# Router stage between two attention layers: low halves of split keys on TensorE, tie count by one scan

**Profiler page.** One profiled execution on the slowest core, in us unless ns is written; L12 is line 12 of the kernel. 1 busy time (PEld: TensorE's weight loads), 2 busy tenths in 40 slices (PEclk: granted clock), 3 DMA queues, 4 the chain that ended last, 5 costly groups with the idle time before them and its releaser, 6 DMA issues.

```text
span 1003.8 us, 19829 instructions
## 1 busy us (share of the span) xinstructions
PE 898.1 (89%) x7228; PEld 685.1 (68%) x7228; DVE 626.4 (62%) x1317; ACT 437.4 (44%) x946; POOL 304.1 (30%) x311
## 2 busy tenths in 40 slices
PE   2997799999997978999999967799999996699996
PEld 1764687878876747878888844587878874366664
DVE  3455577878854594545545465566777764678872
ACT  0442466666664561111111112466666675345442
POOL 8003466767782260000000004000000001476673
PEclk9998799999998798999999977999999999999998
DMA  9788644444333469121111204345565500000000
GB/s 258 219 238 203 113 93 92 93 93 93 62 106 98 138 214 250 46 67 32 32 32 48 65 3 82 74 85 112 107 117 109 106 27 21 0 11 16 16 10 22
DMA packets 98157, 90.45 MB, mean 90 GB/s; under 512 B 43554, under 2 KB 85410, under 8 KB 97954
## 3 DMA queue, kind: packets, MB, share of 16 engines
q1 hardware_dynamic: 98066, 89.25, 36.6%
HBM read 69.36 MB, written 19.63 MB: 89 GB/s over the span
## 4 chain that ended last, share of the span: by engine, by line
PE 72%; DVE 12%; DMA 5%; POOL 3%; ACT 3%; issue 2%; SPq 2%; DVEq 0%; POOLq 0%; ACTq 0%
PE ps L988 13%; PE ps L805 8%; PE ps L859 8%; PE ps L791 8%; PE ps L994 7%; PE ps L819 7%; PE ps L1062 3%; DMA Qz<-mT 3%; PE ps L709 3%; PE ps L1078 2%; PE ps L868 2%; POOL Pr L645 2%; PE ps L779 2%; PE ps L828 1%; DMA X<-x_in 1%
## 5 line engine op out<-in xcount | busy, mean ns | idle before, releaser
L1444 DVE TENSOR_REDUCE ext<-ps 112x2 f32<-112x750 f32 x256 | 232.6, 933 | 66.5 <-PE ps L791 63.4
L1175 ACT ACTIVATE Pr<-ps 125x448 f32<-125x448 f32 x384 | 199.2, 542 | 88.5 <-PE ps L805 75.0
L805 PE MATMUL ps<-Qz,Kp 98*125 98x224 f16 x768 | 130.7, 265 | 14.0 <-DMA Qz<-mT 11.7
L791 PE MATMUL ps<-Kp,Qz 96*112 96x375 f16 x512 | 122.6, 332 | 5.8 <-DMA Qz<-qscr 4.9
L805 PEld LDWEIGHTS ps<-Qz,Kp 98*125 98x125 f16 x768 | 94.8, 137 | 47.2 <-DMA Qz<-mT 15.9
L859 PE MATMUL ps<-wv,ctx 128*125 128x256 f32 x384 | 120.7, 400 | 1.9 <-DVE xT L1417 1.0
L599 POOL TENSOR_TENSOR X<-X,bo 112x256 f32 x32 | 22.5, 724 | 284.6 <-DVE Pr L1362 233.0
L1585 DVE TENSOR_TENSOR Pr<-Pr,ps 128x336 f32<-128x336 f32 (+2 forms) x86 | 32.7, 381 | 88.9 <-ACT Pr L1257 73.8
L819 PE MATMUL ps<-Pr,Vx 125*32 125x112 f32 x3072 | 86.9, 261 | 0.0
L819 PEld LDWEIGHTS ps<-Pr,Vx 125*32 125x32 f32 x3072 | 71.4, 110 | 14.9 <-ACT Pr L1175 10.3
L1589 DVE SCALAR_TENSOR_TENSOR X<-ps,W,X 112x256 f32<-112x256 f32 x167 | 70.7, 477 | 17.3 <-PE ps L994 17.3
(11 more groups left out here) (176 smaller groups left out, 1417.1 us busy)
## 6 DMA issues: line engine op xcount, KB each, us to landing
ctx<-ctxT SPq DMA_DIRECT2D x56, 375.0 KB, 3.7
Kp<-kscr SPq DMA_DIRECT2D x96, 187.5 KB, 4.8
kscr<-ksp SPq DMA_DIRECT2D x24, 375.0 KB, 4.2
Pr<-wexp SPq DMA_DIRECT2D x20, 384.0 KB, 4.2
Qz<-qscr SPq DMA_DIRECT2D x174, 28.0 KB, 4.1
expert<-wexp SPq DMA_DIRECT2D x12, 384.0 KB, 3.9
Pr<-ctxT SPq DMA_DIRECT2D x8, 375.0 KB, 4.5
kscr<-Pr SPq DMA_DIRECT2D x8, 375.0 KB, 3.9
```

Source lines behind the costliest of these rows:

```text
L791: last = mm(ps[0:S, 2 * (p % 2) + u, 0:M], Qz[0:96, q0 + u * S:q0 + (u + 1) * S], Kp[0:96, k0:k0 + M], start=True, stop=True)
L805: last = mm(ps[0:KC, 4 + k % 2, u * 2 * S:(u + 1) * 2 * S], Kp[0:98, k0:k0 + KC], Qz[0:98, q0:q0 + 2 * S], start=True, stop=True)
L1175: A(Pr[g % 2][0:KC, j, GI * t:GI * t + GI, :].rearrange("r h q -> r (h q)"), ps[0:KC, 4 + k % 2, 0:GI * S], ACT.Exp, scale=scale).then_inc ...
L1444: V.tensor_reduce(ext[0:S, 2 * p:2 * p + 2], ps[0:S, 2 * (p % 2):2 * (p % 2) + 2, 0:M], AX_X, red).then_inc(row_maximum_taken, 1)
```

**Timings so far.**

- median of 3 runs: 1002.08 us (996.93 to 1007.6)
- profiled execution: 1005.61 us, span 1003.8 us
- PE busy: 898.1 us (89%)
- DVE busy: 626.4 us (62%)
- ACT busy: 437.4 us (44%)
- POOL busy: 304.1 us (30%)
- chain that ended last: PE 72%, DVE 12%, DMA 5%, POOL 3%, ACT 3%
- router stage, last attention matmuls to first down projection: about 303 to 379.5 us of the span

**Reference program.**

```python
x = x + xattn_0(layernorm(x), ctx)
# router
scores = softmax(layernorm(x) @ classifier.T)            # 40 experts, 32 of them real
_, topk_idx = top_k(scores + e_score_correction_bias, 6) # ties: lower index first
w_full = zeros.at[rows, topk_idx].add(2.5 * scores[topk_idx])
x = x + sum_e w_full[:, e] * (silu(gate_e) * up_e) @ Wd_e.T  (+ zero experts)
# second attention: keys
k = ctx @ Wk.T + bk
```

**Change tried.** A matrix with -1 on its diagonal, in fp16, is set up once by GpSimd. When ScalarE has evicted a batch's high half, TensorE multiplies that half by the matrix and adds the product to the projection that still stands in PSUM; ScalarE then evicts what is left, the low half, with the same bias instruction. The f32 copy and GpSimd's subtraction go. A PSUM bank is now held from a batch's projection to its low half, so the batches from the ninth on rotate over three pairs of banks.

The order on TensorE changes too: the fourth batch moves ahead of the turns, the fifth to eighth come after the logits of sequences 3, 7, 11 and 15, six follow, then the small matmul of used experts, then the last two. ScalarE's Exp no longer stands behind a key batch. The count of ties, which took six steps of a copy and a shifted add, is one multiply-add scan along the row; a mask that is 0 at the start of each group of 40 and 1 elsewhere restarts it. The experts' first projection now waits for the last low half.

```diff
+ROUTER_KEYS = 8
+KEYS_AFTER = {3: 4, 7: 5, 11: 6, 15: 7}
...
         def keys_bank(n):
-            return 2 * n if n < 4 else 4 + 2 * (n % 2)
+            if n < 4:
+                return 2 * n
+            return 4 + 2 * (n % 2) if n < ROUTER_KEYS else (0, 4, 6)[(n - ROUTER_KEYS) % 3]
...
-            for n in range(B):
-                pool.wait_ge(keys_high_ready, B + n + 2)
-                nc.gpsimd.tensor_tensor(nksp[n % NK][:, :, 1, :], kfull[n % 2], nksp[n % NK][:, :, 0, :],
-                                        ALU.subtract).then_inc(keys_low_ready, 1)
+            pool.wait_ge(values_summed, B)
+            nc.gpsimd.memset(c2, 1.0).then_inc(row_starts_set, 1)
+            pool.wait_ge(row_starts_set, 1)
+            nc.gpsimd.memset(c2[:, :, 0:1], 0.0).then_inc(row_starts_set, 1)
...
+                    elif n < ROUTER_KEYS:
+                        pe.wait_ge(keys_low_ready, B + n)
+                    elif n == ROUTER_KEYS:
+                        pe.wait_ge(experts_xT_copied, B + 2)
                     else:
-                        pe.wait_ge(keys_high_ready, B + n)
+                        pe.wait_ge(keys_low_ready, B + n - 1)
...
+                def cut_next_keys(n):
+
+                    pe.wait_ge(keys_high_ready, B + n + 2)
+                    for m in range(C2):
+                        last = mm(ps[:, keys_bank(n) + m, 0:M], minus16[:, :], nksp[n % NK][:, m, 0, :],
+                                  start=False, stop=True, skip_group_check=True)
+                    last.then_inc(next_keys_cut, 1)
...
                     project_next_keys(1)
+                    cut_next_keys(0)
                 project_out(g0 + B - 1)
...
                     project_next_keys(2)
+                    cut_next_keys(1)
+                    project_next_keys(3)
+                    cut_next_keys(2)
...
                         logits(b)
-                    for n in range(3, B - 1):
+                        if b in KEYS_AFTER:
+                            cut_next_keys(KEYS_AFTER[b] - 1)
+                            project_next_keys(KEYS_AFTER[b])
+                    for n in range(ROUTER_KEYS, B - 2):
                         project_next_keys(n)
+                        cut_next_keys(n - 1)
                     pe.wait_ge(used_by_token, 1)
                     mm(ps[0:1, 2, 0:ER], onecol[0:S, :], used[0:S, :], start=True, stop=True).then_inc(used_by_chunks, 1)
-                    project_next_keys(B - 1)
+                    for n in (B - 2, B - 1):
+                        project_next_keys(n)
+                        cut_next_keys(n - 1)
+                    cut_next_keys(B - 1)
...
+                    pe.wait_ge(keys_low_ready, 2 * B + 1)
                     first_gate_up(0)
-                    pe.wait_ge(keys_high_ready, 2 * B + 1)
...
-                        act.wait_ge(keys_low_ready, B + n)
-                        for m in range(C2):
-                            A(kfull[n % 2][:, m, :], ps[:, keys_bank(n) + m, 0:M], ACT.Identity, bias=bqk[1][:, 2 + m:3 + m])
...
+                    def next_keys_low(n):
+
+                        act.wait_ge(next_keys_cut, n + 1)
+                        for m in range(C2):
+                            last = A(nksp[n % NK][:, m, 1, :], ps[:, keys_bank(n) + m, 0:M], ACT.Identity,
+                                     bias=bqk[1][:, 2 + m:3 + m])
+                        last.then_inc(keys_low_ready, 1)
...
-                    next_keys_high(3)
+                        if b - 1 in KEYS_AFTER:
+                            next_keys_low(KEYS_AFTER[b - 1] - 1)
+                            next_keys_high(KEYS_AFTER[b - 1])
                     act.wait_ge(logits_shifted, 1)
                     A(probs, probs, ACT.Exp).then_inc(router_exps_ready, 1)
...
-                    src, step = eq, 1
-                    while step < ET:
-                        dst = (cu, c2)[(step.bit_length() - 1) % 2]
-                        V.tensor_copy(dst[:, :, 0:step], src[:, :, 0:step])
-                        ch.link(V.tensor_tensor(dst[:, :, step:ET], src[:, :, step:ET], src[:, :, 0:ET - step], ALU.add))
-                        src, step = dst, 2 * step
-                    dst = c2 if src is cu else cu
+                    dve.wait_ge(row_starts_set, 2)
+                    flat = lambda t: t.rearrange("q b e -> q (b e)")
+                    ch.link(V.tensor_tensor_scan(flat(cu), flat(c2), flat(eq), 0.0, ALU.mult, ALU.add))
+                    src, dst = cu, c2
```

More of the change, by code:

```diff
@@ L125, in build @@
         ident16 = sb("ident16", [128, 128], F16)
+        minus16 = sb("minus16", [128, 128], F16)
         wq = [sb(f"wq{l}", [128, C2, D]) for l in (0, 1)]
@@ L189, in build @@
         hT = spare1[:, 3 * FI + D + C2 * R:3 * FI + D + (C2 + 6) * R].rearrange("p (c q) -> p c q", c=6)
-        kfull = [spare1[:, 7 * S + C2 * M * n:7 * S + C2 * M * (n + 1)].rearrange("p (c m) -> p c m", c=C2) for n in (0, 1)]
         at = 7 * S + 2 * C2 * M
@@ L268, in build @@
         keys_ctx_loaded = [sem(f"keys_ctx_loaded{r}") for r in range(NK)]
+        next_keys_cut = sem("next_keys_cut")
         keys_stored = [sem(f"keys_stored{r}") for r in range(NK)]
@@ L274, in build @@
         tokens_routed = sem("tokens_routed")
+        row_starts_set = sem("row_starts_set")
         experts_xT_copied = sem("experts_xT_copied")
@@ L582, in _ @@
                                         pattern=[[-1, 128]], channel_multiplier=1).then_inc(ident_ready, 1)
+            nc.gpsimd.memset(minus16[:, :], 0.0).then_inc(ident_ready, 1)
+            pool.wait_ge(ident_ready, 5)
+            nc.gpsimd.affine_select(out=minus16[:, :], in_=minus16[:, :], compare_op=ALU.not_equal, fill=-1.0, base=0,
+                                    pattern=[[-1, 128]], channel_multiplier=1).then_inc(ident_ready, 1)
             for p in (0, 1):
@@ L696, in _ @@
             mm = nc.tensor.matmul
-            pe.wait_ge(ident_ready, 4)
+            pe.wait_ge(ident_ready, 6)
             pe.sem_inc(keys_projected, 1)
@@ L952, in router_turn @@
                         if b == 0:
-                            pe.wait_ge(keys_high_ready, B + 2)
+                            pe.wait_ge(keys_low_ready, B + 2)
                         pe.wait_ge(experts_xT_copied, b + 1)
@@ L961, in logits @@
                         if b == 0:
-                            pe.wait_ge(keys_high_ready, B + 3)
+                            pe.wait_ge(keys_low_ready, B + 3)
                         pe.wait_ge(experts_xT_copied, b + 3)
@@ L1230, in next_keys_high @@
                         last.then_inc(keys_high_ready, 1)
-                    for n in range(3):
+                    def next_keys_low(n):
[4 more added lines that the diff above has]
+                        last.then_inc(keys_low_ready, 1)
+                    next_keys_high(0)
+                    for n in range(1, 4):
                         next_keys_high(n)
+                        next_keys_low(n - 1)
                     act.wait_ge(weights_quantised, B)
@@ L1238, in _ @@
                           ACT.Copy).then_inc(experts_xT_copied, 1)
-                    next_keys_high(3)
+                        if b - 1 in KEYS_AFTER:
+                            next_keys_low(KEYS_AFTER[b - 1] - 1)
+                            next_keys_high(KEYS_AFTER[b - 1])
                     act.wait_ge(logits_shifted, 1)
                     A(probs, probs, ACT.Exp).then_inc(router_exps_ready, 1)
-                    for n in range(4, B):
+                    next_keys_low(ROUTER_KEYS - 2)
+                    next_keys_high(ROUTER_KEYS - 1)
+                    for n in range(ROUTER_KEYS, B):
                         next_keys_high(n)
+                        next_keys_low(n - 1)
+                    next_keys_low(B - 1)
                     in_rest = load_mask(act)
```

**Forecast.** VectorE's routing was taken to bound the kernel from logits to first gate, with TensorE the limit after the change. Gains of 14.7 us, less 3, plus 1.5, made about 13 us: 989 us forecast, range 982 to 999.

**Outcome.** New time over old: 0.9893, so faster.

The changed kernel takes 991.56 us (median of 4 runs, 990.52 to 992.22) against 1002.21 us: 10.65 us less, a ratio of 0.9893 with a 95% interval of 0.9865 to 0.9922. The range of the prediction holds it, and it is just over 1% faster.

What follows compares the result with a forecast made beforehand.

Steps and rivals of the forecast that it cites:

- The routing shrinks from 33.4 to about 16 us: VectorE's routing behind the logits, 33.4 us (334.43 to 367.80) before, would by itself fall to about 16 us.
- The wait for Exp: In VectorE's routing: Exp, at 340.32, stood behind a key batch at the low clock; about 4 us would go.
- the 0.84 to 1.68 forecast: Tie count in VectorE's routing: one scan costs one to two passes of 0.84 us; 8.5 to 9.3 of 10.1 go.
- passes at 2.25 us: VectorE's routing passes while GpSimd subtracts: 2.25 us instead of 0.84; some 5 us in all would go.
- TensorE takes over, and the first gate comes about 30 us behind the logits: Behind the logits TensorE becomes the limit; first gate after about 30 us instead of 44.7, 14.7 us gained.
- the low end of the estimate: Cutting each key batch behind the logits was put at 0.3 to 0.6 us on TensorE.
- net 3 us lost: Ahead of the logits' end: three batches among the turns cost 10 us, sixteen rounds shrink from 17 to about 10.
- 1 to 2 us spared at the experts: At the experts: a shorter wait ahead of them spares 1 to 2 us at the low clock.
- The sum, 13 us: Whole kernel: 14.7 us gained, 3 lost, 1.5 spared, about 13 us faster.
- The way it could end slower, the clock at 1.2 GHz through all turns: Turns at 1.2 GHz throughout: 14 to 16 us added to the logits, whole about 1004 us; chance of slower 0.05.

**Why the prediction was right, and where its sizes were off.**

**The main cause.** The kernel became 10.65 us faster, and by the traces 6.7 us lie in the router stage, because TensorE no longer waits for VectorE there. Between the first key batch and the experts' first gate TensorE's idle time fell from 13.2 to 5.5 us, with 0.9 us more of work, so the stage took 69.1 us instead of 75.8. Before, TensorE waited 12.1 us for VectorE: 4.9 for the normalised tokens ahead of the turns, where the fourth key batch now runs, and 7.2 for the used experts and the first gate, which stood behind VectorE's routing; the routing, shortened, now hides behind the key batches. After, it waited 5.4 us, all for ScalarE.

No single part did this. With the scan alone in the kernel before, VectorE was done 6 us earlier than TensorE reached the matmul of used experts, and the stage gained 1.5 us. With that matmul moved two batches ahead as well, the stage gained 3.6 us. With the copies put back into the changed kernel that matmul came no later (19.9 us behind the logits in both), since VectorE had waited 4.25 us there, and the time was not told apart (ratio 0.9901 against 0.9893). With GpSimd made busy again the stage was 2.3 us longer and the ratio 0.9944. With three batches moved back behind the logits, over three pairs of banks, the stage was 2.7 us longer, though the ratio of 0.9916 is not told apart. What Exp's new place and the fourth batch in TensorE's gap are worth by themselves was not tried; the waits that they ended, 4.0 us of VectorE's and 4.9 of TensorE's, are read from the traces.

**The routing shrinks from 33.4 to about 16 us: right.** It took 15.8 us. The wait for Exp shrank by 4.0 us, as forecast; the scan took 1.49 us, inside the 0.84 to 1.68 forecast; and passes at 2.25 us, beside GpSimd's subtractions, came back to 0.83.

**TensorE takes over, and the first gate comes about 30 us behind the logits: right in kind, 1.1 us short.** It came after 31.1 us (44.7 before). Six batches with cuts took 2.84 us each, and the cut 0.32 us, the low end of the estimate.

**The price ahead of the logits' end, "net 3 us lost": the term that was mis-sized.** The prediction set three more key batches among the turns, at 3.5 us each, against rounds of a turn and logits that would shrink from 17 to 10 us because the clock would mostly stay at 2.4 GHz. The price was 6.9 us: 37.9 us from the first key batch to the last logits, against 31.0. The clock did stay up in most rounds, but the dip that was left had no price in the sum, and it caught a key batch. TensorE waited 1.35 us for ScalarE behind the first turns, then ran short matmuls, and the granted clock was half (0.50) for the third and fourth rounds, a cut and the first of the three batches. That batch, its cut and four rounds took 8.4 us; the next two such blocks took 6.05 us each, which is what the prediction's 3.5 us for a batch and 10 us for sixteen rounds make (3.5 + 2.5 = 6.0). So the dip cost 2.3 us there and about 0.9 in the two rounds before. Without it the price would have been about 3.7 us, an estimate from these rows and not a run. One gain stood in no sum: with GpSimd's subtractions gone an operation of the normalisation that took 1.58 us took 0.17, and the turns began 12.1 us behind the first key batch instead of 13.5, although the fourth batch now stands ahead of them.

**1 to 2 us spared at the experts: right in size.** From first gate to the experts' end it took 206.2 us instead of 207.5. The clock still fell there once. The eight traces spread from 206.2 to 207.9 us, with kernels of both kinds among each other, so this gain is not clear of their scatter.

**The sum, 13 us, came to 8.0 by these terms** (44.7 - 31.1 = 13.6; less 6.9; plus 1.3), inside the measured 7.8 to 13.5 us (1002.21 times the interval). That the forecast of 13 us lies only 2.4 us from the measured 10.65 is in part luck: its own terms fell 5 us short, and the other 2.6 us have no term in it. The two traced executions differ by more than the medians, 15.1 us (1003.8 against 988.7): besides these terms 0.6 ahead of the stage, 4.1 in the second attention and 2.4 behind it. The second attention took 263.4, 264.4 and 263.5 us in the traces of the three kernels whose low halves GpSimd cuts, and 259.3 to 262.3 in the five where TensorE does. In it TensorE waited 4.5 to 4.8 us for loads of queries in the three and 2.6 to 3.6 in the five, and of the 4.1 us between the kernel before and the changed one 2.2 are less busy time of TensorE. What ties this to the change was not found; it is left open.

**The way it could end slower, the clock at 1.2 GHz through all turns, did not come:** two of the sixteen rounds and one of the three batches ran so.

**What to carry to other kernels.**

When two engines end a stage nearly together, shortening one gives only the distance to the other: here the scan alone made VectorE ready 6.3 us sooner and gave 1.5 us, because the next matmul stood in TensorE's own queue behind a key batch. Look at where in the in-order queue of the other engine the answer is awaited, and change both together. And judge a helper engine by what it slows, not by its own busy time: GpSimd's 27 us of work were off the critical path, but making it busy again cost 2.3 us of the stage's 6.7, and about half of the whole gain by the ratio.

**What the runs showed of the hardware.**

**TensorE's clock dipped after a short wait amid small matmuls.** Windows of the changed kernel (start:end, us, PE busy, PEclk, DMA share, GB/s):

```profile
316.00:318.00 2.00, 0.99 (x11) 1.00 0.70 245
318.00:320.00 2.00, 2.00 (x14) 0.50 0.33 122
320.00:322.00 2.00, 2.00 (x7) 0.50 0.00 0
...
324.00:326.00 2.00, 2.00 (x11) 0.79 0.00 0
```

The engine had idled 1.35 us and run turns and logits, then half the clock was granted, 1.2 GHz, and it came back during the key batch. In the kernel with the copies put back for the scan, where TensorE's program is the same, it kept 2.4 GHz longer:

```profile
318.00:320.00 2.00, 2.00 (x22) 1.00 0.61 224
320.00:322.00 2.00, 2.00 (x8) 0.54 0.00 0
322.00:324.00 2.00, 2.00 (x5) 0.60 0.00 0
```

So the place and length of such a dip changed between two kernels though the order of work on TensorE there is the same; here the logits ended 36.4 us behind the first key batch instead of 37.9. With the batches behind the logits and three pairs of banks, turns and logits ran 14 us on end at 0.50 although the profile calls TensorE fully busy: busy in these records does not mean a full clock.

**VectorE and GpSimd hold each other up.** With GpSimd made busy again, a pass of 0.82 us took up to 2.12 when it met a running subtraction of 1.6 us; reductions (0.82 and 1.08 us) and the top-8 search (1.72 us) kept their time. The scaling of X was held up as well, 6.54 us instead of 5.26. The Trainium skill's page "SBUF — State Buffer", section "Who interferes with whom", says that a VectorE instruction with two SBUF inputs contends with a GpSimd instruction that reads SBUF, and that the order of issue decides which of the two is held up. The traces agree, in both directions: passes that met a running subtraction were long, and the subtraction that met the running scan took 2.37 us.

**The scan ran at about half the pace of a plain pass:** 1.49 us against 0.82 for 112 x 640 numbers. The Trainium skill's page "DVE: opcode table, instruction layouts, handler registers and perf-mode slots", section "6. Datapath and trigger behaviour", says that the built-in scan runs at half throughput; this trace agrees.
